# The last block's MLP and routing in two parts of 256 tokens, and another order on GpSimd

**Trace summary.** One profiled execution on the slowest core, in us unless ns is written; L12 is line 12 of the kernel. 1 busy time (PEld: TensorE's weight loads), 2 busy tenths in 40 slices (PEclk: granted clock), 3 DMA queues, 4 the chain that ended last, 5 costly groups with the idle time before them and its releaser, 6 DMA issues.

```text
span 1443.6 us, 23009 instructions
## 1 busy us (share of the span) xinstructions
PE 1269.8 (88%) x7250; PEld 1016.5 (70%) x7250; DVE 900.4 (62%) x2603; ACT 653.2 (45%) x1653; POOL 602.8 (42%) x592
## 2 busy tenths in 40 slices
PE   4798867269999999899999999999997789999976
PEld 3587766136666555699999989889996566666645
DVE  4657765434455456578788887888786544444464
ACT  5445421024443433466666656655664223433332
POOL 0322534756666666400032003603214327777742
PEclk9799988579999999999999999999998799999999
DMA  4100101479999999300011001200001149999984
GB/s 129 49 1 1 43 20 62 141 262 354 354 365 356 343 352 388 109 1 2 1 30 41 1 1 30 73 1 32 34 10 54 53 146 322 331 335 331 322 308 171
DMA packets 75238, 215.08 MB, mean 149 GB/s; under 512 B 13936, under 2 KB 35056, under 8 KB 75120
## 3 DMA queue, kind: packets, MB, share of 16 engines
q1 hardware_dynamic: 50160, 147.25, 28.3%
q0 software_dynamic: 22848, 64.28, 13.2%
q10 hardware_dynamic: 2112, 2.10, 0.4%
HBM read 170.97 MB, written 42.60 MB: 148 GB/s over the span
## 4 chain that ended last, share of the span: by engine, by line
PE 58%; DVE 12%; issue 10%; POOL 7%; DMA 7%; ACT 5%; SPq 1%; POOLq 0%; ACTq 0%; DVEq 0%
PE ps L501 30%; PE ps L1703 11%; PE ps L1726 8%; DMA xg<-xs,xix 4%; POOL xs L653 3%; PE ps L1789 3%; PE ps L1692 2%; PE ps L1715 2%; POOL ys L671 1%; ACT pr L944 1%; DVE cacc L1079 1%; DVE smx L1437 1%; POOL yl L642 1%; DMA wg<-in_moe 1%; PE ps L1949 1%
## 5 line engine op out<-in xcount | busy, mean ns | idle before, releaser
L1703 PE MATMUL ps<-wg,xts 128*128 128x448 f32 (+1 forms) x696 | 297.3, 510 | 3.5 <-issue 2.5
L1726 PE MATMUL ps<-wg,ats 112*128 112x256 f32 (+1 forms) x696 | 191.0, 397 | 9.3 <-DVE ats L1347 8.2
L665 POOL DMA_INDIRECT xg<-xs,xix x174 | 167.4, 962 | 69.2 <-issue 51.3
L1726 PEld LDWEIGHTS ps<-wg,ats 112*128 112x128 f32 (+1 forms) x696 | 118.3, 189 | 105.4 <-DVE ats L1347 96.2
L653 POOL DMA_INDIRECT xs<-xt,slots x128 | 129.1, 1008 | 98.8 <-DVE slots L1212 61.6
L623 POOL TENSOR_TENSOR rstd<-vin,half_c 128x4 f32<-128x4 f32 x16 | 16.4, 1025 | 337.3 <-DVE neg L1121 337.2
L1347 DVE COPY ats<-ps 112x256 f32<-112x256 f32 (+1 forms) x174 | 73.4, 422 | 129.2 <-PE ps L1715 129.0
L671 POOL DMA_INDIRECT ys<-pl,yix x116 | 118.3, 1020 | 82.1 <-ACT pl L889 41.5
L874 ACT ACTIVATE sg<-ps 128x224 f32<-128x224 f32 (+1 forms) x174 | 58.9, 339 | 183.4 <-PE ps L1703 183.4
L944 ACT ACTIVATE pr<-ps,smx 128x256 f32<-128x256 f32 x256 | 117.4, 477 | 3.1 <-DVE smx L1439 3.0
L1703 PEld LDWEIGHTS ps<-wg,xts 128*128 128x128 f32 x696 | 106.4, 192 | 5.3 <-issue 3.8
(11 more groups left out here) (281 smaller groups left out, 3586.0 us busy)
## 6 DMA issues: line engine op xcount, KB each, us to landing
wg<-in_moe SPq DMA_DIRECT2D x95, 704.0 KB, 6.3
wg<-in_moe SPq DMA_DIRECT2D x79, 608.0 KB, 5.7
pl<-ys SPq DMA_DIRECT2D x16, 512.0 KB, 3.8
pl<-in_w_att SPq DMA_DIRECT2D x10, 512.0 KB, 7.8
yres<-ys SPq DMA_DIRECT2D x8, 512.0 KB, 10.4
mraw<-in_w_mix SPq DMA_DIRECT2D x7, 512.0 KB, 4.4
wg<-ys SPq DMA_DIRECT2D x6, 512.0 KB, 7.5
xg<-xs,xix POOLq DMA_INDIRECT x174, 5.3
```

The lines of the kernel that those rows point to most:

```text
L665: pool.indirect_dma_start(xg[g % NX][:].bitcast(U32), None, xs, bass.IndirectOffsetOnAxis(ap=xix[:, j:j + 1], axis=0)).then_inc(xg_in[g % ...
L1703: mm = nc.tensor.matmul(ps[:, 2 + g % 2, 0:n], xts[g % 2][:, c], wg[g % NW][:, c * n:(c + 1) * n], start=c == 0, stop=c == DC - 1, skip_gr ...
L1726: mm = nc.tensor.matmul(ps[:, 6 + g % 2, 0:D], ats[g % 2][0:n, k], wg[g % NW][0:n, o + k * D:o + (k + 1) * D], start=k == 0, stop=k == 1, ...
```

**Timings so far.**

| what | value |
| --- | --- |
| median of 3 runs | 1449.2 us (1448.83 to 1455.89) |
| the profiled execution's own time | 1445.36 us |
| its span in the profile | 1443.6 us |
| mean granted clock of TensorE | 0.947 |
| PE busy | 1269.8 us, 88% |
| DVE busy | 900.4 us, 62% |
| ACT busy | 653.2 us, 45% |
| POOL busy | 602.8 us, 42% |

**Reference program.**

```python
def _L0_attn_ref(x, ...):
    h = _rmsnorm(x)
    x = x + _mamba_fallback(h, W_in, conv_w, conv_b, W_out)
    h = _rmsnorm(x)
    m = relu(h @ W_mlp1.T) @ W_mlp2.T
    return x + m

def _routing(x2d, gate_w):
    logits = x2d @ gate_w.T
    rw, scores = softmax(logits), sigmoid(logits)
    _, sel = top_k(scores, 4)
    w = take_along_axis(rw, sel)
    return w / w.sum(-1), sel

x = _layernorm(x + _L0_attn_ref(x, ...))
x = _layernorm(x + _L0_ffn_ref(x, ...))      # routing, 32 experts and 16 chunks
x = _layernorm(x + _L1_attn_ref(x, ...))
x = _layernorm(x + _L1_ffn_ref(x, ...))      # routing, 16 experts and a shared one
```

**Patch.** The first layer's work after the block's mixer is counted in units instead of blocks: blocks 0 to 2 are units 0 to 2, and the last block's four tiles are units 3 and 4 of two tiles each. The last block's MLP runs as two times eight steps of 256 tokens, each half with its own residual sum, layer norm and routing; block 2's norm and routing are laid into the first half, the first half's into the second. The last block's second rms norm moves into the MLP of block 2. On GpSimd the scatters of blocks 1 and 2 and the pows come in another order. The norms' small tiles are used in halves (`n_cols`, `n_free`). In the second layer only the indices of the units change.

```diff
+UNITS = [(0, b * TT, TT) for b in range(LAST)] + [(0, LAST * TT, 2), (0, LAST * TT + 2, 2)]
+U1 = len(UNITS)
+UNITS += [(1, b * TT, TT) for b in range(N_BLK)]
+HALF_BLK = BLK // 2
...
-        norms = [("m", b) for b in range(N_BLK)] + [("e", 0)]
+        norms = [("m", u) for u in range(U1)] + [("e", 0)]
...
+        def n_tiles(n):
+
+            if n[0] == "m":
+                return UNITS[n[1]][1:]
+            return (n[1] * TT + 2 * n[2], 2) if len(n) == 3 else (n[1] * TT, TT)
+
+        def n_cols(n):
+
+            first, k = n_tiles(n)
+            return slice(first % TT, first % TT + k)
+
+        def n_free(n):
+
+            r = n_rank[n]
+            return r - 1 if r and n_cols(norms[r - 1]).start != n_cols(n).start and n_tiles(norms[r - 1])[1] == n_tiles(n)[1] else r
+
+        n_sum = {n: sum(n_tiles(o)[1] for o in norms[:i + 1]) for i, n in enumerate(norms)}
...
             def ln_pow(n):
+                at = n_cols(n)
                 pool.wait_ge(ln_v, 2 * n_rank[n] + 1)
-                if n_rank[n]:
-                    pool.wait_ge(ln_x, n_rank[n])
-                power(rstd, vin).then_inc(ln_pw, 1)
+                if n_free(n):
+                    pool.wait_ge(ln_x, n_free(n))
+                nc.gpsimd.tensor_tensor(rstd[:, at], vin[:, at], half_c[:].broadcast_to([P, n_tiles(n)[1]]), ALU.pow).then_inc(ln_pw, 1)
                 pool.wait_ge(ln_pw, 2 * n_rank[n] + 1)
                 pool.wait_ge(ln_v, 2 * n_rank[n] + 2)
-                nc.gpsimd.tensor_tensor(shift[:], neg[:], rstd[:], ALU.mult).then_inc(ln_pw, 1)
+                nc.gpsimd.tensor_tensor(shift[:, at], neg[:, at], rstd[:, at], ALU.mult).then_inc(ln_pw, 1)
...
-            def scatter(layer, b, some=range(TT)):
-                pool.wait_ge(slot_rdy, N_BLK * layer + b + 1)
-                for t in some:
+            def scatter(u, some=None):
+                _, first, n = UNITS[u]
+                pool.wait_ge(slot_rdy, u + 1)
+                for t in range(n) if some is None else some:
                     for k in range(TOP_K):
-                        i = b * TT + t
+                        i = first + t
+                        b = i // TT
                         pool.indirect_dma_start(xs, bass.IndirectOffsetOnAxis(ap=slots[:, i, k:k + 1], axis=0),
                                                 xt[:, i].bitcast(U32), None).then_inc(scat[b], 16)
...
-            for b in range(N_BLK):
+            for b in range(LAST):
                 rms_pow(1, b)
                 if b:
                     ln_pow(("m", b - 1))
                 x_sum(b)
                 for ct in range(CT):
                     if b >= 2:
-                        scatter(0, b - 2, [ct])
-                    if b < LAST:
-                        y_low(b + 1, ct)
+                        scatter(b - 2, [ct])
+                    y_low(b + 1, ct)
                 if b + 2 < N_BLK:
                     rms_pow(0, b + 2)
+            rms_pow(1, LAST)
+            x_sum(LAST)
+            scatter(1, [0])
+            ln_pow(("m", LAST - 1))
+            scatter(1, [1, 2, 3])
             ln_pow(("m", LAST))
-            scatter(0, LAST - 1)
-            scatter(0, LAST)
+            scatter(2, [0, 1])
+            ln_pow(("m", U1 - 1))
+            scatter(2, [2, 3])
+            for u in range(LAST, U1):
+                scatter(u)
...
             def xt_out(u, c):
-                act.wait_ge(tl_mm, DC * u + c + 1)
+                n = UNITS[u][2]
                 if u:
                     act.wait_ge(g_mm, u)
-                if u > N_BLK and c == 0:
-                    act.wait_ge(sh_lo, u - N_BLK)
+                if n < TT:
+                    act.wait_ge(tl_mm, DC * (u + 1))
+                    nc.scalar.copy(xte[:, :, 0:n * P], ps[:, 7].rearrange("p (c t) -> p c t", c=DC)).then_inc(xte_ev, DC)
+                    return
+                act.wait_ge(tl_mm, DC * u + c + 1)
+                if u > U1 and c == 0:
+                    act.wait_ge(sh_lo, u - U1)
                 nc.scalar.copy(xte[:, c], ps[:, 7]).then_inc(xte_ev, 1)
...
-            def mlp_sum(b):
-                dve.wait_ge(m2_mm, (b + 1) * MT)
+            def mlp_sum(u):
+                _, first, n = UNITS[u]
+                b = first // TT
+                dve.wait_ge(m2_mm, (u + 1) * MT)
                 dve.wait_ge(x01, b + 1)
-                nc.vector.tensor_tensor(xb(b), tok_sum(2), xb(b), ALU.add).then_inc(res_dn, 1)
+                at = xt[:, first:first + n, 0:D]
+                sums = tok_sum(2) if n == TT else ps[:, 2 + u - LAST].rearrange("p (t d) -> p t d", t=2)
+                nc.vector.tensor_tensor(at, sums, at, ALU.add).then_inc(res_dn, 1)
...
             def mlp_up(b, j):
-                n = b * MT + j
+                n, w = b * MT + j, width(b)
+                tok = slice(j // MT * w, (j // MT + 1) * w)
...
-                product(ps[:, 4 + j % 3], [(w_m1_t(c, j), (h2h[:, c], h2l[:, c])) for c in range(DC)]).then_inc(m1_mm, 1)
+                product(ps[:, 4 + j % 3, 0:w], [(w_m1_t(c, j % MT), (h2h[:, c, tok], h2l[:, c, tok])) for c in range(DC)]).then_inc(m1_mm, 1)
...
-                for t in range(TT):
+                for t in range(width(b) // P):
                     tok = slice(t * P, (t + 1) * P)
-                    mm = product(ps[:, 2 + t // 2, tok_out(t)], [((rh[:, n % NR, tok], rl[:, n % NR, tok]), w_m2_t(j))],
-                                 first=j == 0 and t % 2 == 0, last=j == MT - 1)
+                    mm = product(ps[:, 2 + t // 2 + j // MT, tok_out(t)], [((rh[:, n % NR, tok], rl[:, n % NR, tok]), w_m2_t(j % MT))],
+                                 first=j % MT == 0 and t % 2 == 0, last=j % MT == MT - 1)
                 mm.then_inc(m2_mm, 1)
...
-    for b in range(N_BLK):
-        if b != LAST:
-            do(out, b)
-            do(x1, b)
+    for b in range(LAST):
+        do(out, b)
+        do(x1, b)
         if b:
             do(stats, b - 1)
-        if b + 1 < N_BLK:
-            if b:
-                do(proj, b + 1, 0)
-            do(x1f, b)
-            if b:
-                do(proj, b + 1, 1)
-            do(scale2, b)
-            if b:
-                do(conv, b + 1, 0)
-            do(proj, b + 1, 2)
-            do(conv, b + 1, 1)
-            do(prod, b + 1, 0)
-            do(t2, b)
-            do(proj, b + 1, 3)
-        else:
-            do(x1f, b)
-            do(scale2, b)
-            do(t2, b)
+            do(proj, b + 1, 0)
+        do(x1f, b)
+        if b:
+            do(proj, b + 1, 1)
+        do(scale2, b)
+        if b:
+            do(conv, b + 1, 0)
+        do(proj, b + 1, 2)
+        do(conv, b + 1, 1)
+        do(prod, b + 1, 0)
+        do(t2, b)
+        do(proj, b + 1, 3)
         if b:
             do(norm, b - 1)
             do(tl, b - 1, 0)
-        if b + 1 < N_BLK:
-            do(conv, b + 1, 2)
-            do(prod, b + 1, 1)
+        do(conv, b + 1, 2)
+        do(prod, b + 1, 1)
         for j in range(MT + 2):
             if j < MT:
                 do(up, b, j)
             if j >= 2:
                 do(down, b, j - 2)
-            if b + 1 < N_BLK:
+            if j == 0:
+                do(conv, b + 1, 3)
+                do(prod, b + 1, 2)
+            if j == 1:
+                do(prod, b + 1, 3)
+            if b:
                 if j == 0:
-                    do(conv, b + 1, 3)
-                    do(prod, b + 1, 2)
-                if j == 1:
-                    do(prod, b + 1, 3)
-            if b:
-                if j == 1:
                     do(tl, b - 1, 1)
-                if j == 3:
+                if j == 2:
                     do(logit, b - 1)
                     do(route, b - 1)
-                if j == 4:
+                if j == 3:
                     do(route_more, b - 1, 1)
                     do(route_act, b - 1)
-                if 5 <= j <= MT:
-                    do(route_more, b - 1, 2)
-                if j == MT:
+                if 4 <= j <= 6:
+                    do(route_more, b - 1, (2, 3, 100)[j - 4])
+                if j == 6:
                     do(rank, b - 1)
+                if j == 7:
                     do(slot, b - 1)
                     do(msum, b - 1)
             if b + 2 < N_BLK:
                     do(scale1, b + 2)
                 if j == 5:
                     do(t1, b + 2)
-            if b == LAST - 1 and j == 6:
-                do(out, LAST)
-                do(x1, LAST)
+            if b == LAST - 1:
+                if j == 4:
+                    do(out, LAST)
+                    do(x1, LAST)
+                if j == 5:
+                    do(x1f, LAST)
+                if j == 6:
+                    do(scale2, LAST)
+                if j == MT:
+                    do(t2, LAST)
         do(res, b)
-    do(stats, LAST)
-    do(norm, LAST)
-    for c in range(DC):
-        do(tl, LAST, c)
-    do(logit, LAST)
-    do(route, LAST)
-    do(route_more, LAST, 1)
-    do(route_act, LAST)
```

(157 more changed lines are left out.)

78 lines of the change are left out of this document (42 added, 36 removed).

**After the run.** The edit hardly moved the run time (-0.42%).

The changed kernel takes 1444.1 us (median of 16 runs, 1438.2 to 1451.0); the kernel before took 1452.0 us beside it (16 runs, 1441.2 to 1457.6). The ratio is 0.9958 with a 95% interval of 0.9940 to 0.9976: 6.1 us less, with 3.5 to 8.7 us as bounds. (The two medians lie 7.9 us apart; this text goes by the ratio and its interval.) That is a gain, but 16 us were forecast, and the time lies just above the forecast range.

A forecast was written before the change was run, and what follows sets the result against it. The prediction took GpSimd's chain of scatters as the bound: last issue at about 271 instead of 292.3 us gives 21 us, less 5 us for waits leaves 16 us, so 1433 us, range 1424 to 1443 us.

The forecast's parts named there:

- GpSimd's scatters set the end of the stage: First layer, GpSimd: experts cannot start before all 64 scatters land; 32 go in one row, one every 1.27 us.
- From block 1's slots on, 48 scatters and four pows give a floor of 271 us for the end of the last issue: GpSimd from about 205 us: scatters 61 us, pows about 5 us; floor about 271 against 292.3 us, 21 us sooner.
- 5 us are taken off for two waits: GpSimd waiting for the two half norms, as VectorE carries two units' routing beside the MLP's splits: 5 us, an estimate.
- Block 2's routing ends about halfway through the last MLP, 15 to 20 us sooner: Last block's MLP: with its norm moved into the MLP in front, block 2's routing ends some 15 to 20 us sooner.
- the way to a slower time: VectorE routing holds up the MLP's splits: gather near 306 us, about 1457 us; slower by over 0.5% had chance 0.05.
- The 8.20 us for which TensorE waits for h2t mostly go: TensorE ahead of the last MLP: moving the last block's norm into the MLP in front mostly removes the 8.20 us wait.
- Nothing is set aside for the other blocks: The only deduction was 5 us for the half norms; no term covered the other blocks.
- The expert stage shifts as a whole, so that all of the gain reaches the end: First layer's expert stage, behind the scatters: it moves as a whole, so 16 us reach the end.

**Why the prediction was wrong.**

The main cause of the measured 6.1 us: eight of block 2's sixteen scatters are now issued between the pows of the last block's two half norms, so that 24 instead of 32 scatters stand behind the last pow. That saves 8 x 1.27 = 10.1 us of GpSimd's row; the last pow came 2.9 us later, so the last scatter and the first gather moved by about 7 us (gather 298.21 to 291.38 us). With both pows put ahead of these scatters again the kernel took 1.0005 (0.9985 to 1.0025) of the time before: the gain was gone. It also needs the earlier second norm of the last block: with that put back alone the time was 1.0004 (0.9976 to 1.0031) of before, and with the earlier norm as the only change 0.9981 (0.9960 to 1.0002). How much of the 6 us each brings is not settled: the time of the earlier norm alone fits no gain as well as half of it.

- *GpSimd's scatters set the end of the stage.* Right. The experts' first gather comes when the last scatter has landed, and eight scatters added behind the last one moved the gather by 7.1 us and cost 6.8 us, give or take 5.
- *From block 1's slots on, 48 scatters and four pows give a floor of 271 us for the end of the last issue; 5 us are taken off for two waits.* This is the step that failed. The row began at 211.24 us, not at 205 us: VectorE gave block 1's slots at 210.9 instead of 206.2 us, with the last block's norm now ahead of them, and 3.2 us of this start are a stretch at half clock that other executions did not have (in two of them the row began at 207.6 us). Then GpSimd waited 9.12 and 0.81 us for the half norms, 9.9 us in all. The last issue ended at 285.1 us, not at 276 us, and so came 7.3 instead of 16 us sooner. The count from block 1's slots on is not the limit: six more scatters in the long wait moved the gather by no more than executions differ (289.61 against 291.38 us).
- *Block 2's routing ends about halfway through the last MLP, 15 to 20 us sooner.* It ended 8 us sooner: the slots came at 238.9 instead of 246.9 us. The forecast took the last MLP at its old length, while the change lays all of block 2's norm and routing and most of the first half's into it on VectorE, whose order is fixed. TensorE's stay in it grew from 27.2 to 36.3 us, 6.1 us of it standing still, with 1.55 us for block 2's norm and 2.61 us for its mask as the longest waits. With some 4 to 5 us of VectorE work left out (low parts of the relu, block 2's weights), 33.7 instead of 37.65 us passed from the last block's rms pow up to the first half's pow, and the gather came 5 us sooner after the same start, a part of which is the clock. VectorE was named in the forecast as the way to a slower time; it did not make the kernel slower, but it took more than the 5 us set aside.
- *The 8.20 us for which TensorE waits for h2t mostly go.* They went (0.28 us left), but only 5.2 us of an earlier MLP start came of it, and the longer MLP used them up. With the norm moved alone, TensorE waits 10.60 us for block 2's norm instead, and the last pow comes 1.9 us sooner.
- *Nothing is set aside for the other blocks.* A term put at nothing without a reason. The change also reorders the routing steps inside block 1's MLP, and from the pow of block 1's second rms norm to that of block 2's 52.4 to 55.3 us passed in the six kernels with the new order, against 51.0 us in the two with the old one.
- *The expert stage shifts as a whole, so that all of the gain reaches the end.* Only in part. After the same start, gathers 7.3 and 7.1 us later (both pows ahead of block 2's scatters; eight scatters more) moved the first norm behind the experts by 5.5 and 5.2 us, and a gather 4.9 us sooner (less VectorE work) moved it by 3.9 us. From the first gather to that norm the traces have 284.9 us before and 290.0 us after, with 3.4 and 7.3 us in which TensorE waited for later gathers. With the norm put back, where an early gather (291.81 us) brought no gain, it was 293.3 us with 10.3 us of such waits. These are single executions, and why the later gathers come late stays open.

**What to carry to other kernels.**

When an engine's row of issues ends a stage, count what stands behind its last wait: a change helps by the issues that it gets ahead of that wait, less the delay of the wait itself. Work laid into a gap on one engine still has to go through the in-order queue of another, so the length of the stretch that takes it in has to be worked out anew, engine by engine. What an earlier start is worth has to be asked of the stage behind it too: here some three quarters of it reached that stage's end. And a wait that is taken away shows what stood behind it: here 8.20 us for one norm turned into 10.60 us for another until the order of TensorE's transposes changed too.

**What the runs showed of the hardware.**

- A stretch at half clock comes and goes between executions of the same instructions. In the changed kernel's profile the granted clock was 0.50 (1.2 GHz) from 184 to 188 us; in that of the kernel with less VectorE work, the same up to there, 1.00 (2.4 GHz). The rms pow behind it came at 204.04 and 200.38 us, 3.66 us apart, of which 0.49 us were there before. The windows, after first:

```profile
184.00:188.00 4.00, 4.00 (x16) 3.61 (x15) 2.06 (x5) 3.18 (x5) 3.09 (x4) 0.50 0.21 78
```

```profile
184.00:188.00 4.00, 4.00 (x31) 3.74 (x30) 2.24 (x6) 3.40 (x7) 3.09 (x4) 1.00 0.28 105
```

  TensorE had stood still for 1.28 us shortly before, at 180.55 us (0.38 us in the other). The Trainium skill, "TensorE: Matmul & The Clock Gate", section "What's actually happening", says that the moment of the switch is not tied to the kernel and varies from run to run; that agrees with these two rows, here with 3.2 us of a dependent chain.

- The landing of the last scatter went with what else was loading. Behind the last issue the gather waited 6.32 us in the changed kernel, where the experts' six first weight loads ran beside it (DMA share 1.02 from 285 to 290 us), and 2.38 us with both half norms' pows ahead of block 2's scatters, where they had ended by then (0.18 from 297 to 302 us):

```profile
285.00:290.00 5.00, 0.00 (x0) 0.00 (x0) 0.00 (x0) 0.00 (x0) 0.06 (x1) 0.50 1.02 420
```

```profile
297.00:302.00 5.00, 0.00 (x0) 0.00 (x0) 0.00 (x0) 0.00 (x0) 2.01 (x4) 0.50 0.18 55
```

  With eight scatters more behind the last one it was 2.04 us; in the five other traces, 5.6 to 6.1 us. So where the last issue moves from behind these loads into them, some 4 us are lost again in the landing. The Trainium skill, "DMA: Bandwidth & Descriptors", section "Anatomy of one DMA — SWDGE (gpsimd) path", puts most of a DMA's fixed cost into the receipt of the write and calls the making of descriptors small. In this stage it is the other way round: the receipt is paid once, 2.0 to 6.3 us, and the issue of 1.27 us for each of the scatters sets the row.
